# Extra matmuls behind each piece of two stages, in the two steps that fill a pipeline of samples

## The chip, the cores and the metric

The kernel runs on one core of a Trainium2 chip. The metric is the device time of one execution in microseconds (us), the median of several runs. Of the engines, TensorE (PE, its weight loads PEld) multiplies matrices into the eight banks of PSUM, VectorE (DVE), ScalarE (ACT) and GpSimd (POOL) work element by element, and SyncE (SP) issues the transfers.

## The reference

Sixteen samples `x` (256 rows of 128) pass through two layers of a decoder, each with attention, cross attention and a feed-forward part, and after each of the six parts the row is normalised (`x = layernorm(x + part(x))`). The kernel calls the six parts A to F:

```python
x = _layernorm(x + _L0_attn_ref(x, ...))            # A: windowed attention over 32 neighbours, and 64 pooled latents
x = _layernorm(x + _L0_xattn_ref(x, ctx_1024, ...)) # B: three rounds of slot attention on 1601 context rows, then a GRU
x = _layernorm(x + _L0_ffn_ref(x, ...))             # C: attention of 16 heads with two of 8 experts
x = _layernorm(x + _L1_attn_ref(x, ...))            # D: a selective scan over the 256 rows, 16 states
x = _layernorm(x + _L1_xattn_ref(ctx_1024, x, mask_BxS2_bf1, ...))  # E: context attends to x
x = _layernorm(x + _L1_ffn_ref(x, ...))             # F: the best of 8 experts
```

All of it is in float32; the samples do not depend on each other.

## The kernel before

The samples run through three chains: A and B, then C and D, then E and F. In one *step* each chain works on another sample: while the first chain has sample n, the second has n-1 and the third n-2. So the first step (named `"a"`) has only the first chain, the second (`"ac"`) has two, then thirteen steps (`"ace"`, a loop on the hardware) have all three, and `"last"`, `"ce"` and `"e"` empty the pipeline. These are 18 steps. A step ends when all engines have reported and SyncE has opened the next one (`end_step`, L2034 on; `step_sync`).

Each chain is written, for each engine, as a Python generator: between two `yield`s lies one *piece*, some instructions that belong together, with the semaphore waits at its head. `weave` (L127) sets the order in which the pieces of the chains stand on an engine, from a table of turns (`TURNS`, L24) for each kind of step: `"a2 c2 a1"` is two pieces of the first chain, two of the second, one of the first. An engine runs its instructions in that order. In step a there is one chain, and its pieces stand one behind the other.

The pieces of the first chain on TensorE are 91 a step (`a_tensor` and `b_tensor`):

- A, 30 pieces: transposes of the sample (L414), projections (L419 to L430), then per tile of queries a block of scores (L398, with the mask added by a matmul of 96x512 bf16, L399), the transposes of the probabilities (L474), the products with the values (L479, with gates L481 and L482), and a transpose of the result (L405).
- B, 61 pieces: transposes of the context (L794) and the sample (L800), then three iterations. Each has a query (L761, and a mean by a matmul, L764, two pieces), seven groups of scores (L771) of two context tiles each, seven groups of products (L780) that stand two groups behind the scores, and the GRU: L816, L820 and L821, L825 and L826.

A group of scores waits until ScalarE has taken the exponentials of the group before (L972), since there is one bank for them. The context's load for the next sample is issued by SyncE when the last products (L780) of B's third iteration are done (`step_sync`, `B.2.u_p6`), and the step ends no earlier than that load.

PSUM's eight banks are split: two for the first chain (`pa`), three for the second (`pc`), three for the third (`pf`). `d_sel` is a constant of D, 96 partitions, 32 blocks of 128 columns, bf16.

Of the kernel before, what the change touches and what calls it, by code (L numbers as in the profile page):

```python
# [23 lines left out]
TURNS = {  # L24
    "a": {
        "tensor": "",
        "vector": "",
        "scalar": "",
        "pool": "",
    },  # L30
    "ac": {
        "tensor":
# [94 lines left out]
def weave(turns, **parts):  # L127

    for turn in turns.split():
        if turn[0] in parts:  # L130
            for _ in range(int(turn[1:])):
                next(parts[turn[0]], None)
    for part in parts.values():
        for _ in part:
            pass
# [36 lines left out]
def build(nc, w, out, known):  # L172

    ctx = ExitStack()
    with ctx:
        def sb(name, shape, dt=F32):
            return ctx.enter_context(nc.sbuf_tensor(name, shape, dt))
# [17 lines left out]
        pa, pc, pf = banks[:, 0:2, :], banks[:, 2:5, :], banks[:, 5:8, :]  # L195
# [786 lines left out]
        def b_scalar(a):  # L982
            z = SB
            for part, (lo, hi) in enumerate(((0, 8 * P), (8 * P, SC))):
                yield
                a.wait_ge(*at(f"B.pT_p{part}"))
                mark(a, "scalar", a.activation(z.pT[:, lo:hi], pa[:, :, :].rearrange("p b c -> p (b c)")[:, 0:hi - lo], ACT.Copy), "B.pT" if part else "B.pTa")
            yield
            b_query_scalar(a, 0)
            for r in range(ITERS):  # L990
                k = f"B.{r}"
                for g in range(MP):
                    yield
                    b_exponentials(a, k, g)
                yield
                a.wait_ge(*at(f"{k}.uT_p"))
                mark(a, "scalar", a.activation(z.uT, pa[:, 1, 0:S], ACT.Copy), f"{k}.uT")
                yield
                b_sigmoid(a, k, 0)
                yield  # L1000
                b_sigmoid(a, k, 1)
                yield
                b_tanh(a, k)
                if r + 1 < ITERS:
                    yield
                    b_query_scalar(a, r + 1)
            yield
            norm_scalar(a, "B", 0)
# [369 lines left out]
        d_sel = sb("d_sel", [96, 2 * DS, P], BF16)  # L1378
# [392 lines left out]
        def e_tensor(pe):  # L1771
            z = SE
            for k in range(len(E_FILLS)):
                yield
                e_fill(pe, k)
            yield
            for k in range(len(E_FILLS) - 3, len(E_FILLS)):
                pe.wait_ge(*at(f"E.f{k}"))
            for n in range(NU + 1):
                for c in range(EG):  # L1780
                    if n < NU and c < EP:
                        yield
                        e_scores(pe, n, c)
                    if n >= 1:
                        yield
                        e_transposes(pe, n - 1, c)
                        if c >= 1:
                            yield
                            e_products(pe, n - 1, c - 1)
                if n >= 1:  # L1790
                    yield
                    e_products(pe, n - 1, EG - 1)
            for i in range(TT):
                yield
                pe.wait_ge(*at("E.oT0" if i else f"E.att{NU - 1}"))
                for h in range(EH):
                    m = pe.transpose(pf[:, h // 4, P * (h % 4):P * (h % 4) + P], z.o[:, h, i, :], ident[:, :])
                m.then_inc(*done("tensor", f"E.oT_p{i}"))
                yield
                pe.wait_ge(*at(f"E.oT{i}"))  # L1800
                for h in range(EH):
                    m = pe.matmul(pf[:, 2, P * i:P * i + P], z.oT[:, i, h, :], e_vo[:, h, :], start=h == 0, stop=h == EH - 1)
            m.then_inc(*done("tensor", "E.y_p"))
# [150 lines left out]
        def f_tensor(pe):  # L1954
            z = SF
            yield
            pe.wait_ge(*at("E.x1"))
            for i in range(TT):
                m = pe.transpose(pf[:, 0, P * i:P * i + P], X[2][:, i, :], ident[:, :])
            m.then_inc(*done("tensor", "F.xT_p"))  # L1960
            yield
            pe.wait_ge(*at("F.xT"))
            for i in range(TT):
                pe.matmul(pf[:, 0, S + P * i:S + P * i + P], XT[2][:, P * i:P * i + P], f_wg[:, :], start=True, stop=False)
                m = pe.matmul(pf[:, 0, S + P * i:S + P * i + P], ones_row[:, :], f_bg[:, :], start=False, stop=True)
            m.then_inc(*done("tensor", "F.l_p"))
            def experts(i):
                if i:
                    pe.wait_ge(*at("F.sel0"))
                for k in range(2):  # L1970
                    m = pe.matmul(pf[:, 1 + k, :], XT[2][:, P * i:P * i + P], f_we[:, 4 * k:4 * k + 4, :], start=True, stop=True)
                m.then_inc(*done("tensor", f"F.h_p{i}"))

            yield
            experts(0)
            yield
            pe.wait_ge(*at("F.hot"))
            for i in range(TT):
                m = pe.transpose(pf[0:FE, 0, P * i:P * i + P], z.hot[:, i, :], ident[:, :])
            m.then_inc(*done("tensor", "F.hotT_p"))  # L1980
            yield
            pe.wait_ge(*at("F.hotT"))
            for i in range(TT):
                m = pe.matmul(pf[:, 0, S + P * i:S + P * i + P], z.hotT[0:FE, i, :], f_be[:, :], start=True, stop=True)
            m.then_inc(*done("tensor", "F.b_p"))
            yield
            experts(1)
# [54 lines left out]
        def ab_tensor(pe, first):  # L2042
            yield from a_tensor(pe, first)
            yield from b_tensor(pe)
# [5 lines left out]
        def ab_scalar(a):  # L2050
            yield from a_scalar(a)
            yield from b_scalar(a)

        def cd_tensor(pe):
            yield from c_tensor(pe)
            yield from d_tensor(pe)
# [13 lines left out]
        def ef_tensor(pe):  # L2070
            yield from e_tensor(pe)
            yield from f_tensor(pe)
# [15 lines left out]
        def of(names, **parts):  # L2088
            return {name: part for name, part in parts.items() if name in PARTS_OF.get(names, names)}

        def step_tensor(pe, names):
            marks.begin()
            weave(TURNS[names]["tensor"], **of(names, e=ef_tensor(pe), c=cd_tensor(pe), a=ab_tensor(pe, names == "a")))

        def step_vector(v, names):
            marks.begin()
# [133 lines left out]
        @block.tensor  # L2230
        def _(pe):
            pe.wait_ge(s_id, 4)
            pe.wait_ge(s_weights, WEIGHTS_LOADED)
            b_setup_tensor(pe)
            c_setup_tensor(pe)
            e_setup_tensor(pe)
            pe.wait_ge(*at("setup.end"))
            for names in STEPS:
                if names == "ace":
                    with pe.Fori(0, FULL):  # L2240
                        step_tensor(pe, names)
                        end_step(pe, "tensor")
                else:
                    step_tensor(pe, names)
                    if names != STEPS[-1]:
                        end_step(pe, "tensor")
# [79 lines left out]
```

## Time and profile before

| | us |
|---|---|
| median of 3 runs (5994.39 to 6000.59) | 5999.01 |
| the profiled execution's own time | 5998.36 |
| its span, from the first to the last instruction | 5996.4 |
| busy in the span: PE / DVE / ACT / POOL | 5182.8 / 4369.9 / 2909.1 / 1467.2 |
| setup ends, step a begins | 64 |
| step ac begins | 297 |
| the first step with three chains begins | 585 |

The profile is of one execution. A busy TensorE is not TensorE at its peak: the profile also has the clock that the throttle granted it, and over the span its mean was 0.927 of full speed. Matmuls are pipelined and their ends are modelled, so the time from one start to the next is the better measure. In the timeline, instructions of one kind that follow each other are merged, and an idle time before them stands in brackets with what ended it. A float32 matmul shows as two instructions, a transpose as one.

### The profile page before, as it was taken

The numbers are of one execution on the slowest core, as the hardware profiler recorded it, in microseconds if no ns is written. First come the engines' busy times: TensorE is split into PE (matmuls) and PEld (weight loads), VectorE is DVE, ScalarE is ACT, GpSimd is POOL, SyncE is SP. The second block draws the span as 40 slices with busy tenths as digits, with TensorE's granted clock in tenths as the row PEclk, the third lists the DMA queues.
The fourth block names the chain that finished last, engine by engine and source line by source line (L and its number), as shares of the span: only waits on it lengthen the run. The fifth ranks groups of instructions, "written<-read, shape, count | busy, mean of one in ns | idle before, by whom it ended". The sixth has DMA issues, their size and how long they took to land.

```text
span 5996.4 us, 85301 instructions
## 1 busy us (share of the span) xinstructions
PE 5182.8 (86%) x31072; PEld 3934.0 (66%) x31072; DVE 4369.9 (73%) x9792; ACT 2909.1 (49%) x6658; POOL 1467.2 (24%) x417
## 2 busy tenths in 40 slices
PE   4576998979899897989989798998979889898977
PEld 3454776757677575767757576775757667675655
DVE  3367787877778787787878778687777868777653
ACT  1233554545455454545545455554545556454433
POOL 1032231313123131312313131231213223232310
PEclk6778998989899898999989899998989999998999
DMA  1000000000000000000000000000000000000000
GB/s 40 8 5 8 1 6 10 1 15 1 15 1 1 15 1 15 1 15 1 1 15 1 15 1 14 3 1 15 1 15 1 12 5 1 15 1 8 1 8 2
DMA packets 76765, 45.04 MB, mean 8 GB/s; under 512 B 7306, under 2 KB 75892, under 8 KB 76276
## 3 DMA queue, kind: packets, MB, share of 16 engines
q1 hardware_dynamic: 76276, 38.76, 2.4%
q8 instruction: 278, 4.55, 0.3%
q14 instruction: 211, 1.73, 0.1%
HBM read 36.65 MB, written 2.10 MB: 6 GB/s over the span
## 4 chain that ended last, share of the span: by engine, by line
PE 60%; DVE 21%; issue 6%; DMA 5%; ACT 5%; POOL 2%; SPq 1%; DVEq 0%; ACTq 0%
PE ps L1768 11%; PE ps L1758 11%; DMA area<-in_ctx 5%; PE ps L1748 5%; PE ps L771 4%; PE ps L1145 3%; PE ps L780 3%; PE ps L398 3%; PE ps L1491 2%; PE ps L479 2%; DVE area L1816 2%; DVE area L1537 1%; DVE area L505 1%; DVE area L504 1%; PE ps L1137 1%
## 5 line engine op out<-in xcount | busy, mean ns | idle before, releaser
L1346 POOL TENSOR_TENSOR area<-area 128x2048 f32<-128x2048 f32 x128 | 576.3, 4503 | 2279.0 <-DVE area L1197 1250.7
L1758 PE MATMUL ps<-area 128*128 128x128 f32 (+1 forms) x7680 | 1027.7, 279 | 24.8 <-DVE area L1833 23.7
L1768 PE MATMUL ps<-kvT,area 128*128 128x512 f32 (+1 forms) x2048 | 998.5, 569 | 37.4 <-DVE area L1816 35.4
L1816 DVE CUSTOM_DVE_ANT_0 area<-ps,area 128x512 f32<-128x512 f32 (+1 forms) x1024 | 696.2, 680 | 439.9 <-PE ps L1768 433.3
L1758 PEld LDWEIGHTS ps<-area 128*128 128x128 f32 (+1 forms) x7680 | 941.1, 193 | 73.6 <-DVE area L1833 47.5
L1902 ACT ACTIVATE area<-ps 128x512 f32<-128x512 f32 (+1 forms) x1024 | 583.4, 570 | 726.1 <-PE ps L1748 723.2
L1748 PEld LDWEIGHTS ps<-ident,area 128*128 128x128 f32 (+1 forms) x3840 | 462.0, 142 | 393.8 <-issue 181.3
L1748 PE MATMUL ps<-ident,area 128*128 128x128 f32 (+1 forms) x3840 | 601.8, 277 | 43.2 <-ACT area L1894 26.2
L1613 POOL TENSOR_TENSOR area<-area 128x1024 f32<-128x1024 f32 x128 | 300.9, 2372 | 1162.5 <-ACT area L1574 604.9
L1362 POOL TENSOR_TENSOR area<-area 128x2048 f32<-128x2048 f32 x96 | 465.7, 4858 | 313.3 <-DVE area L1279 118.0
L1894 ACT ACTIVATE area<-area 128x1857 f32<-128x1857 f32 x256 | 471.6, 1842 | 78.8 <-DVE area L1821 78.8
L972 ACT ACTIVATE area<-ps,area 128x256 f32<-128x256 f32 (+1 forms) x624 | 290.6, 473 | 445.9 <-DVE area L933 372.8
L771 PE MATMUL ps<-area 128*128 128x256 f32 (+1 forms) x1248 | 356.2, 406 | 41.7 <-ACT area L972 28.1
L1320 ACT ACTIVATE c_prob<-ps,area 128x256 f32<-128x256 f32 x512 | 237.6, 469 | 293.5 <-DVE area L1266 292.4
L1768 PEld LDWEIGHTS ps<-kvT,area 128*128 128x128 f32 x2048 | 319.6, 192 | 85.8 <-DVE area L1816 68.0
L780 PEld LDWEIGHTS ps<-area 128*128 128x128 f32 (+1 forms) x2496 | 347.5, 206 | 42.1 <-DVE area L925 24.1
L780 PE MATMUL ps<-area 128*128 128x129 f32 (+1 forms) x2496 | 363.1, 292 | 7.6 <-DVE area L925 7.4
L933 DVE TENSOR_REDUCE area<-ps 128x2 f32<-128x512 f32 (+1 forms) x336 | 217.2, 646 | 201.4 <-PE ps L771 195.8
L1222 DVE TENSOR_REDUCE area<-area 128x256 f32<-128x2048 f32 x128 | 291.7, 2279 | 54.8 <-POOL area L1362 54.6
L1145 PEld LDWEIGHTS ps<-area,c_probT 128*128 128x128 f32 x2048 | 257.6, 194 | 87.2 <-ACT c_probT L1328 58.9
L1537 DVE TENSOR_TENSOR_SCAN area<-area 128x1024 f32<-128x1024 f32 x128 | 295.9, 2311 | 3.3 <-ACT area L1597 2.0
L1145 PE MATMUL ps<-area,c_probT 128*128 128x64 f32 x2048 | 270.9, 276 | 27.6 <-ACT c_probT L1328 26.9
(381 smaller groups left out, 9260.4 us busy)
## 6 DMA issues: line engine op xcount, KB each, us to landing
area<-in_ctx SPq DMA_DIRECT2D x32, 768.0 KB
e_mask<-in_mask_BxS_bf SPq DMA_DIRECT2D x16, 200.1 KB, 3.2
X<-in_x SPq DMA_DIRECT2D x16, 128.0 KB, 2.1
out<-X SPq DMA_DIRECT2D x16, 128.0 KB, 2.0
area<-in_ctx SPq DMA_DIRECT2D x32, 32.5 KB
kvT<-in_L_ffn_Wq SPq DMA_DIRECT2D x1, 512.0 KB
area<-in_L_ffn_Wk SPq DMA_DIRECT2D x1, 512.0 KB
f_we<-in_L_ffn_We SPq DMA_DIRECT2D x1, 512.0 KB
```

Source lines behind the costliest of these rows:

```text
L771: o = pe.matmul(pa[0:rows(m), 0, S * (m % 2):S * (m % 2) + S], z.pT[:, P * m:P * m + rows(m)], z.qk, start=True, stop=True)
L780: o = pe.matmul(pa[:, 1, S * j:S * j + P + 1], z.att[0:rows(m), m % B_RING, P * j:P * j + P], z.pw[0:rows(m), m % B_RING, :], start=m == 0 ...
L1145: m = pe.matmul(pc[:, 2, CD * i:CD * i + CD], ct_[h % 2][:, j, P * i:P * i + P], z.v[:, j, h % 8, :], start=j == 0, stop=j == TT - 1)
L1346: mark(g, "pool", g.tensor_tensor(z.e.rearrange("p (h d e) -> p h d e", h=4, e=CE), over(z.mix[:, i, 4 * j:4 * j + 4, :].unsqueeze(2), [P, ...
L1362: mark(g, "pool", g.tensor_tensor(to, weights, heads, ALU.mult), f"C.prodo{n}")
L1537: mark(v, "vector", v.tensor_tensor_scan(z.s[j].rearrange("p n t -> p (n t)"), z.dA[j].rearrange("p n t -> p (n t)"), z.s[j].rearrange("p ...
L1748: m = pe.transpose(pf[0:erows(t), 1, P * (t % 4):P * (t % 4) + P], SE.s[o % 2][:, P * t:P * t + erows(t)], ident[:, :])
L1758: m = pe.matmul(pf[:, 2, 0:P], SE.pT[g % E_RING][0:erows(t), t % 4, :], SE.kv[0:erows(t), t, :], start=t == 0, stop=t == ET - 1)
L1768: pe.matmul(pf[:, 0, 0:hi - lo], SE.q[:, h, P * i:P * i + P], kvT[0][:, lo:hi], start=True, stop=True)\
L1816: mark(v, "vector", v.tensor_tensor_reduce(out=z.s[n % 2][:, lo:hi], in0=pf[:, 0, 0:hi - lo], in1=z.neg[:, lo:hi], scale=1.0, scalar=z.mx[ ...
L1894: mark(a, "scalar", a.activation(z.s[o % 2], z.s[o % 2], ACT.Exp, bias=z.nmx[:, h, i:i + 1], accum_out=z.rs[:, h, i:i + 1]), f"E.exp{o}")
L1902: mark(a, "scalar", a.activation(z.pT[g % E_RING][:, 0:n_t, :].rearrange("p t q -> p (t q)"), pf[:, 1, 0:P * n_t], ACT.Copy), f"E.pT{g}")
```

## The change

In the steps `"a"` and `"ac"` the first chain's generator on TensorE is wrapped. After each `yield` of it, so behind each of its pieces and once ahead of the first, two matmuls are issued: both with the same 96x128 weights from `d_sel`, with 512 columns of `d_sel` each, bf16, into bank 0 of `pf`, which belongs to the third chain. That chain does not run in these steps, nothing reads the bank, and the matmuls signal nothing. They need `d_sel`, which is ready since the setup. Other steps and other engines keep their instructions.

```diff
+        def warmed(pe, part):
+            for _ in part:
+                for k in (0, 4):
+                    pe.matmul(pf[:, 0, :], d_sel[:, 0, :], d_sel[:, k:k + 4, :], start=True, stop=True)
+                yield
...
         def step_tensor(pe, names):
             marks.begin()
-            weave(TURNS[names]["tensor"], **of(names, e=ef_tensor(pe), c=cd_tensor(pe), a=ab_tensor(pe, names == "a")))
+            ab = ab_tensor(pe, names == "a")
+            weave(TURNS[names]["tensor"], **of(names, e=ef_tensor(pe), c=cd_tensor(pe), a=warmed(pe, ab) if names in ("a", "ac") else ab))
```

The new matmuls stand ahead of the waits of the piece that follows. On TensorE, at the query of B's first iteration in step a (L761 and L764 are its two pieces):

```order
 L800 MATMUL ps<-ident,X 128x128 x2
+L2059 MATMUL ps<-d_sel 128x512 x2
 L761 MATMUL ps<-area,b_A 128x256
+L2059 MATMUL ps<-d_sel 128x512 x2
 L764 MATMUL ps<-area,b_mean 128x256
```

A pair now stands between the two pieces of the query, which followed each other directly. On TensorE at the end of the same iteration, from the last scores to the last products:

```order
 L771 MATMUL ps<-area 65x256
-L780 MATMUL ps<-area 128x129 x8
+L2059 MATMUL ps<-d_sel 128x512 x2
+L780 MATMUL ps<-area 128x129 x4
+L2059 MATMUL ps<-d_sel 128x512 x2
+L780 MATMUL ps<-area 128x129 x4
+L2059 MATMUL ps<-d_sel 128x512 x2
 L816 MATMUL ps<-area,b_hhT 128x256 x2
+L2059 MATMUL ps<-d_sel 128x512 x2
 L780 MATMUL ps<-area 128x129 x2
+L2059 MATMUL ps<-d_sel 128x512 x2
```

Four pairs now stand between the last scores and the last products. On TensorE in step ac, in the middle of A (L1145 and L1137 are pieces of C):

```order
 L482 MATMUL ps<-a_ro,area 96x128
-L1145 MATMUL ps<-area,c_probT 128x64 x4
-L398 MATMUL ps<-area 96x512
-L399 MATMUL ps<-a_maskb,identb 96x512
-L398 MATMUL ps<-area 96x512
-L399 MATMUL ps<-a_maskb,identb 96x512
+L2059 MATMUL ps<-d_sel 128x512 x2
+L1145 MATMUL ps<-area,c_probT 128x64 x4
+L398 MATMUL ps<-area 96x512
+L399 MATMUL ps<-a_maskb,identb 96x512
+L398 MATMUL ps<-area 96x512
+L399 MATMUL ps<-a_maskb,identb 96x512
```

A pair behind a piece of A stands here ahead of a piece of the other chain.

## Rows read from the trace of the kernel before

**Rows 1.** Windows by step: us, busy us (instructions) of each engine, granted clock, DMA share, GB/s
```profile
64.00:170.00 106.00, 69.22 (x250) 44.66 (x250) 34.92 (x85) 17.47 (x33) 0.00 (x0) 0.53 0.03 8
170.00:283.00 113.00, 70.26 (x293) 52.60 (x293) 36.13 (x102) 33.61 (x108) 0.00 (x0) 0.74 0.00 1
297.00:584.00 287.00, 207.98 (x971) 149.40 (x971) 204.99 (x364) 107.94 (x294) 90.11 (x24) 0.77 0.02 7
584.00:935.00 351.00, 316.25 (x1937) 242.08 (x1937) 271.18 (x610) 181.31 (x416) 89.93 (x24) 0.95 0.03 7
```
**Rows 2.** Windows of short stretches: stage A, stage B, step ac
```profile
109.20:112.50 3.30, 0.68 (x4) 0.21 (x3) 2.44 (x2) 0.00 (x0) 0.00 (x0) 1.00 0.00 0
...
215.00:232.00 17.00, 10.58 (x25) 7.16 (x26) 4.96 (x12) 3.95 (x14) 0.00 (x0) 0.50 0.00 0
232.10:252.40 20.30, 12.12 (x72) 9.74 (x70) 6.61 (x19) 7.60 (x23) 0.00 (x0) 1.00 0.00 1
...
372.00:382.10 10.10, 9.51 (x31) 5.90 (x32) 4.17 (x6) 1.08 (x5) 0.00 (x0) 0.50 0.00 0
...
402.70:426.50 23.80, 18.95 (x84) 15.15 (x84) 16.25 (x35) 6.46 (x19) 8.02 (x2) 0.50 0.01 1
```
**Rows 3.** Timeline of TensorE in step a, second iteration of B
```profile
216.10 1.22 PE L761 MATMUL ps<-area,b_A 128*128 128x256 f32 x2 [6.01 <-DVE area L902]
217.11 1.06 PE L764 MATMUL ps<-area,b_mean 128*128 128x256 f32 x2
...
227.53 2.07 PE L771 MATMUL ps<-area 128*128 128x256 f32 x4 [1.83 <-ACT area L972]
...
231.44 1.40 PE L771 MATMUL ps<-area 128*128 128x256 f32 x4
...
237.64 1.13 PE L771 MATMUL ps<-area 128*128 128x256 f32 x4 [0.94 <-ACT area L972]
...
240.61 0.65 PE L771 MATMUL ps<-area 128*65 128x256 f32 x2 [0.94 <-ACT area L972]
...
244.17 0.61 PE L780 MATMUL ps<-area 65*128 65x129 f32 x4
```
**Rows 4.** Chain that ended last, around the end of step a: start, us, what
```profile
283.48 13.57 DMA area<-in_ctx
```
**Rows 5.** Timeline of TensorE, bf16 matmuls at both levels: start, us, line, tiles, shape
```profile
107.31 0.63 PE L399 MATMUL ps<-a_maskb,identb 96*96 96x512 bf16 x1
107.73 1.72 PE L398 MATMUL ps<-area 128*96 128x512 f32 x2
...
504.01 0.38 PE L1470 MATMUL ps<-d_bc,d_sel 96*128 96x256 bf16 x2
504.23 0.38 PE L1440 MATMUL ps<-d_bc,d_sel 96*128 96x256 bf16 x2
```
**Rows 6.** Timeline of TensorE in step a, stage A
```profile
65.61 2.07 PE L419 MATMUL ps<-XT,a_w 128*128 128x256 f32 x4 [0.58 <-DVE XT L525]
67.62 1.12 PE L423 MATMUL ps<-XT,a_wg 128*64 128x256 f32 x2
...
112.30 1.32 PE L474 MATMUL ps<-ident,area 96*96 96x96 f32 x8 [2.62 <-DVE area L505]
...
130.27 0.40 PE L405 MATMUL ps<-ident,area 96*128 96x96 f32 x1
...
176.89 1.22 PE L761 MATMUL ps<-area,b_A 128*128 128x256 f32 x2 [0.52 <-DVE area L872]
```
**Rows 7.** Timeline of TensorE in step ac
```profile
297.32 0.68 PE L414 MATMUL ps<-ident,X 128*128 128x128 f32 x2 [3.75 <-SPq L2142]
...
469.62 0.69 PE L820 MATMUL ps<-ident,area 128*128 128x128 f32 x2 [8.10 <-DVE area L890]
```
**Rows 8.** Timeline of TensorE in the setup, transposes of one shape
```profile
40.66 0.42 PE L1067 MATMUL ps<-ident,area 128*128 128x128 f32 x1
...
47.10 0.27 PE L1072 MATMUL ps<-ident,area 128*128 128x128 f32 x1
```

## The prediction

> **What bounds the kernel now.** I first cut the trace into the stretches of the steps. Step a (64 to 297 us) has one sample in flight, step ac (297 to 584 us) two, and the first of the sixteen later steps is shown for comparison [rows 1]. What to see there: in the steady step TensorE is busy 316 of 351 us at a mean granted clock of 0.95, so the added matmuls could do nothing for it, and it gets none. In step a the mean is 0.53 in stage A and 0.74 in stage B, in step ac 0.77. The clock has two levels, 1.2 and 2.4 GHz, so a mean of 0.77 over 287 us means 2 x 0.23 x 287 = 132 us at the low one. That is what the change can win from.
>
> Second, the clock in short stretches [rows 2]. In stage A it reached the high level only for a few us, after the four matmuls of a block of scores, and fell again in the wait that follows. In each of B's three iterations it was low from the query on until the products had joined the scores, then high for some 20 us, and it fell in the 6.01 us in which TensorE waits for the GRU's elementwise work [rows 3]. In step ac it was low in stretches where TensorE was nearly always busy (9.51 of 10.10 us): being busy alone did not raise it.
>
> Third, the chain that ended last: the load of the next context is issued when the last products of B's third iteration are done, takes 13.57 us and ends step a [rows 4]. So whatever delays those products delays the step one to one, and the GRU behind them is covered.
>
> **The price of a pair.** After each piece of A and B two matmuls of 96x512 bf16 run, 91 pairs a step, 182 in all. The mask's matmul has that shape: 107.31 to 107.73 us, 0.42 us at the low clock. At the high clock two of half the width take 504.01 to 504.23 us, which is 0.22 us for one of full width [rows 5]. A pair is thus 0.85 us low, 0.44 us high: 80 to 155 us of TensorE in all, of which only what does not fit into waits counts. TensorE runs in order, so a pair that outlasts the wait behind it delays the next piece.
>
> **Stage A in step a.** Of 30 places most have a wait of 0.74 us or more, which with the 0.2 us by which a matmul's modelled end lies behind the next one's possible start (0.63 against 0.42 us for L399) holds a pair. Too short are: L405 behind the products, twice, with no wait (0.85 us each; the first is shown), L423 with none (0.7 us), and eight places with waits of 0.32 to 0.58 us, of which the first and the last are shown (together 1.7 us) [rows 6]. Sum +4.1 us. Against it, a pair in the wait of 2.62 us behind each of five blocks of scores [rows 6] should raise the clock more often and hold it over the eight transposes behind; these take about 1.3 us low, so 0.65 us each, -3 us.
>
> **Stage B in step a, per iteration.** The query's second matmul follows the first without a wait (L761, L764): +0.85 us. The first two groups of scores wait 1.8 us each, so the pair is free there. The third group is the first with products behind it: 227.53 to 231.44 us without an idle moment. Two pairs at the low clock would add 1.7 us less about 0.3 us of gaps, and the clock rises on the way: +1.0 us. Later groups wait 0.94 us at the high clock (L771 at 237.64); two pairs are 0.88 us: nothing. At the end scores, two groups of products, b_hhT and the last products follow each other from 240.61 to 244.17 us [rows 3]: four pairs, 1.76 us, less 0.4 us of gaps: +1.3 us. The pair behind the GRU's matmuls lies in the 6.01 us. Together 3.15 us, three times: +9.5 us. I do not count on an earlier rise: between the query and the third group TensorE would still wait in each group, and it stayed low in denser stretches [rows 2].
>
> **Step a: 4.1 - 3 + 9.5 = +10.6 us**, passed on by the context's load.
>
> **Step ac.** The pair ahead of the first transpose cannot use the 3.75 us before it, since that wait ends with the step's opening [rows 7]; it and the next one delay C's transpose too: +1.5 us. In A's middle, 355 to 411 us, 14 pairs stand between pieces that follow each other directly: 14 x 0.44 = 6.2 us, two thirds on the path, since both chains need TensorE there: +4 us. For it the low stretches 372 to 382 and 402.7 to 411 us may now be held high: some 18 us of nearly solid TensorE work halve, half of that on the path: -5 us. B's first iteration ends in a wait of 8.10 us for VectorE, which is busy with C [rows 7]: 0. The second costs about 1 us, most of its waits being for ScalarE and VectorE; the third has low groups and D's sums between: query 0.85, a group 0.85, end 1.3: +3 us. Scattered low stretches around 480 us held high: -1 us. Sum +3.5 us, and this is the softest term: if all 91 pairs came to 0.63 us (0.85 in 46% of the time, 0.44 in the rest), they would be 57 us; with none on the path it is 0 less what the clock gives. I take the value near the rows that show waits on other engines, since VectorE is as busy as TensorE here (205 and 208 us of 287) [rows 1].
>
> **Sum.** The profiled execution took 5998.36 us (span 5996.4), 0.65 us under the median of 5999.01. 5998.4 + 10.6 + 3.5 = 6012.5; the gaps are rough, I say 6012 us, +0.2%. VectorE, ScalarE, GpSimd and the queues issue what they did.
>
> Do transposes raise the clock? Sixteen in a row in the setup took 0.42 us each and, when the next came, 0.27 us [rows 8]: the clock had risen after them. The Trainium skill (TensorE: Matmul & The Clock Gate, Part 4: PE-mode transpose) says the high clock does not engage for transposes, because they are not counted as activity like other matmuls. By that rule my -3 us in stage A would be lost and the sum 6015; the trace here disagrees with it, so I keep the term.
>
> **Rivals.**
> 1. *The pairs fit (20%).* The waits hold more than I allow and step ac stays paced by VectorE; what is left is L405 and the queries, 3 us: 6001. For it: 205 us of VectorE in ac. Against it: places with no wait at all, such as L764.
> 2. *The clock stays high (13%), faster.* The pair in each wait of 2.0 to 2.6 us of stage A is enough to keep the granted clock at 1.0 from the first block of scores on. Then of 69 us of busy TensorE in stage A [rows 1], some 56 on the path, half goes: -28 us. Nine low groups in B go from 3.91 to 2.97 us: -8.5, with +5.5 for queries and ends at the high price. In ac the 132 us hold 95 us of work, 48 us are saved, half on the path, -24, and 40 us of pairs come back to a third, +13. Sum -42: 5956 us. It decides itself at 112 to 126 us: does the clock hold over the waits? Against it: in the high stretches behind blocks of scores it fell within one wait. The Trainium skill (same page, Why this matters for your kernels) advises leaving no idle gaps between bursts so that the throttle does not return; by this advice this rival is what happens, and the trace agrees insofar as every fall shown follows a wait.
> 3. *Step ac pays in full (12%).* Two chains share TensorE, and each pair also pushes the other chain's piece: half of the 57 us lands on the path, 5998 + 10.6 + 28 = 6037.
> 4. *My forecast (55%)*: 6004 to 6022.
>
> That the matmuls change nothing but TensorE's order is sure: nobody reads their bank and they signal nobody.
>
> **How the numbers follow.** A difference below 0.2% (12 us) is about what a measurement of this kernel can tell from no change. Slower by more: the upper two thirds of the forecast (36%) and rival 3 (12%), 48%. Within: the rest of the forecast (19%) and most of rival 1 (18%), 37%. Faster: rival 2 and a little of rival 1, 15%. The range, 5988 to 6034, holds the forecast, rival 1, half of rival 3 and the weak end of rival 2.
>
> **What would show it.** Right: the context load of step a starts 8 to 13 us later than 283.5 us; L764 starts 1.9 us instead of 1.0 us behind L761; the group that starts an iteration's products takes about 5 us; the clock of stage B is still low at each query; from step ac's end to the program's end nothing changes. Wrong: the mean clock of stage A above 0.75, or the context load earlier than now (rival 2); L764 near its old distance (rival 1); step ac longer by over 15 us (rival 3).

## The result, and the profile after

The changed kernel takes 5969.53 us (median of 11 runs, 5956.70 to 5986.93) against 6000.72 us before (11 runs, 5994.39 to 6012.42): ratio 0.9948, 95% interval 0.9937 to 0.9959. It is 0.5% faster; the prediction was 6012 us, range 5988 to 6034. The profiled execution took 5964.76 us, span 5962.8 us.

The windows by step of the changed kernel, which answer to [rows 1]:

```profile
63.00:162.00 99.00, 77.66 (x310) 44.58 (x310) 35.29 (x86) 17.48 (x33) 0.00 (x0) 0.67 0.03 9
162.00:279.00 117.00, 93.20 (x398) 61.35 (x399) 35.88 (x100) 33.65 (x108) 0.00 (x0) 0.79 0.00 1
295.00:584.00 289.00, 231.93 (x1153) 153.96 (x1153) 206.04 (x364) 108.29 (x294) 90.20 (x24) 0.85 0.02 7
```

Each window covers its stage. The granted clock rose in all of them, 0.53 to 0.67 in stage A, 0.74 to 0.79 in B, 0.77 to 0.85 in step ac. Yet step a begins at 63.61 us (64.37 before), step ac at 295.96 (297.32), the first three-chain step at 584.32 (584.78): the two steps that were changed are 0.3 us longer together (520.7 against 520.4). The gain lies where no instruction was changed. The thirteen three-chain steps, before and then after:

```profile
584.50:5153.50 4569.00, 4092.42 (x25181) 3138.22 (x25181) 3530.17 (x7930) 2357.64 (x5408) 1168.36 (x312) 0.95 0.03 7
```
```profile
584.50:5120.50 4536.00, 4093.45 (x25181) 3138.68 (x25180) 3531.55 (x7930) 2358.98 (x5408) 1168.67 (x312) 0.95 0.03 7
```

33 us less, with the same instructions, the same busy time and the same clock. So it was idle time. The view of waits (us in total, times, the longest) names it. Before:

```profile
PE ps L414 <- issue: 130.4, 24, 8.5
...
DVE XT L525 <- PE ps L414: 38.2, 14, 3.6
```

After:

```profile
PE ps L414 <- issue: 97.1, 12, 8.7
...
DVE XT L525 <- PE ps L414: 6.4, 6, 3.1
```

"issue" is a wait for nothing that the profile shows. 24 waits became 12, 33.3 us went, and VectorE's copy of the transposed sample (L525) no longer waits for them. The chain that ended last shows one place, the first return to the loop's start. Before (start, us, what):

```profile
932.01 0.06 SPq L2142
932.07 3.92 issue
935.99 0.47 PE ps L414
936.46 2.77 issue
939.23 0.37 PE ps L414
939.60 2.54 PE ps L1705 x12
```

After:

```profile
928.70 0.06 SPq L2151
928.76 4.46 issue
933.22 0.69 PE ps L414 x2
933.90 2.56 PE ps L1705 x12
```

SyncE opens the step (L2142, L2151), then some 4 us pass in which TensorE has nothing to wait for, and before the change another 2.77 us between the first transpose and the second. This second wait is there in all 12 returns to the loop's start before (2.45 to 3.14 us) and in none after.

Before, one packet of the instruction queue q8, which experiment 7 shows to be TensorE's, moves in each of the two waits (932.6 to 936.0 us, then 936.2 to 939.3 us; packets, MB, share):

```profile
q8 instruction: 1, 0.02, 2.4%
...
q8 instruction: 1, 0.02, 2.2%
```

In the whole program it moves 278 packets, 4.55 MB together, 16.4 KB each. The changed kernel moves 281: three more, for 727 more instructions on TensorE (728, and one wait less).

### The profile page after: what moved, and what is told of

It reads as the page before. It is cut to its first block, busy times and chain, and to the rows that moved or that the text cites. A ratio compares the mean times of both kernels' runs of the same rounds, so it can differ in the third digit from the quotient of the medians.

```text
span 5962.8 us, 86028 instructions
## 1 busy us (share of the span) xinstructions
PE 5242.9 (88%) x31436; PEld 3949.7 (66%) x31436; DVE 4372.5 (73%) x9792; ACT 2911.1 (49%) x6658; POOL 1467.7 (25%) x417
## 4 chain that ended last, share of the span: by engine, by line
PE 61%; DVE 21%; DMA 5%; issue 5%; ACT 5%; POOL 2%; SPq 1%; DVEq 0%; ACTq 0%
PE ps L1768 11%; PE ps L1758 11%; DMA area<-in_ctx 5%; PE ps L1748 5%; PE ps L771 4%; PE ps L780 3%; PE ps L1145 3%; PE ps L398 3%; PE ps L1491 2%; PE ps L479 2%; DVE area L1816 2%; DVE area L505 1%; DVE area L504 1%; DVE area L1537 1%; POOL area L1362 1%
## 5 line engine op out<-in xcount | busy, mean ns | idle before, releaser
L1222 DVE TENSOR_REDUCE area<-area 128x256 f32<-128x2048 f32 x128 | 291.8, 2280 | 57.9 <-POOL area L1362 57.7
L1145 PEld LDWEIGHTS ps<-area,c_probT 128*128 128x128 f32 x2048 | 254.8, 192 | 85.9 <-ACT c_probT L1328 58.1
L1197 DVE TENSOR_REDUCE area<-area 128x256 f32<-128x2048 f32 x128 | 291.5, 2277 | 5.3 <-POOL area L1346 5.3
```

What stands on the lines that cost most here:

```text
L1145: m = pe.matmul(pc[:, 2, CD * i:CD * i + CD], ct_[h % 2][:, j, P * i:P * i + P], z.v[:, j, h % 8, :], start=j == 0, stop=j == TT - 1)
```

## The experiments

Three theories. **Place**: the program's instructions are brought in stretches of fixed size; after a jump back to the loop's start TensorE needs the stretch that holds the start, and, where that start lies at a stretch's end, at once the next one. The 364 matmuls, 728 instructions with their weight loads, stand ahead of the loop and moved it away from such an end. **Clock**: the added matmuls hand the loop another clock. **Fill**: they gain in steps a and ac themselves.

### 1. Only the place is changed

```diff
             pe.wait_ge(s_id, 4)
+            for _ in range(432):
+                pe.wait_ge(s_id, 4)
```

 Theory place: the wait of 2.5 to 3.1 us between the two transposes (L414) at 12 starts of the loop goes, 12 x 2.75 = 33 us, and nothing else changes: 5968 us, step a 232.9 and step ac 287.5 us long as before. Theory clock (the added matmuls leave the clock in another state at the loop's entry, which carries on) and theory fill (the added matmuls gain in steps a and ac themselves): the waits stay, 6000 us.

Measured: 5969.73 us, ratio 0.9940 (0.9927 to 0.9954), the changed kernel's time with none of its matmuls. The waits (fence below) are those of the changed kernel, step a is 230.3 us long and ac 289.5. Theories clock and fill are out as causes of the gain.

```profile
PE ps L414 <- issue: 96.9, 12, 8.5
...
DVE XT L525 <- PE ps L414: 5.1, 7, 3.2
```

### 2. All matmuls, and the place put back

```diff
             pe.wait_ge(s_id, 4)
+            for _ in range(83):
+                pe.wait_ge(s_id, 4)
```

> The changed kernel with 40 more instructions that wait for nothing at TensorE's start, so that the loop stands again where it stands in the kernel before, counted in stretches of 256 instructions. All added matmuls stay. Theory place: the 12 waits of 2.5 to 3.1 us between the two transposes (L414) come back, 5969.5 + 33 = 6002 us, so that the matmuls by themselves are worth nothing that can be measured. Theory clock and theory fill: 5970 us, no such wait.

Measured: 6000.30 us, ratio 1.0004 (0.9995 to 1.0013). The waits are back, and between the same two transposes (timeline of TensorE below). With the place as before, 182 pairs of matmuls are worth nothing, to within 0.13%. The trace counts 768 instructions more on TensorE than before, 728 of the matmuls and 40 that wait; 768 is three times 256.

```profile
PE ps L414 <- issue: 128.1, 24, 8.4
...
DVE XT L525 <- PE ps L414: 37.5, 14, 3.6
```
```profile
1285.44 0.47 PE L414 MATMUL ps<-ident,X 128*128 128x128 f32 x1 [8.26 <-issue]
1288.51 0.37 PE L414 MATMUL ps<-ident,X 128*128 128x128 f32 x1 [2.60 <-issue]
```

### 3. Matmuls in stage A of step a alone

The edit (its first part is shown) also adds waits, as in experiment 2, that put the loop where the changed kernel has it.

```diff
+        def ab_filled(pe, names):
+            part = a_tensor(pe, names == "a")
+            yield from warmed(pe, part) if names == "a" else part
+            yield from b_tensor(pe)
```

> The added matmuls stand only behind the pieces of stage A in step a (31 of the 182 pairs), and instructions that wait for nothing put the loop where it stands in the changed kernel. Theory place: 12 waits are gone as in the changed kernel, 5968 us less what stage A gains: from the sample's first transpose to the first transpose of the context (L794) 98.7 us as in the changed kernel instead of 106.2, while stage B keeps 39.2 and 38.5 us for its first two iterations, so the context's load starts near 276 us instead of 281.3, and the time is near 5961 us. Rival: stage A's gain is eaten by stage B's first iteration, whose clock starts lower without the matmuls: 5967 us. Theory clock without place: 6000 us or more, since few of the matmuls are left.

Measured: 5964.76 us, ratio 0.9933 (0.9919 to 0.9946), which cannot be told from experiment 1: the median is 5 us lower, but the intervals overlap, and it lies between the expectation (5961) and its rival (5967). Stage A took 102.6 us, not 98.7, step a 229.3 us and step ac 290.3. In the seven profiles without matmuls stage A takes 103.2 to 106.2 us, and in the three with pairs at all 182 places 98.7 to 99.4. Its length goes with the granted clock of the stage: 106.2 us at 0.53 (before), 103.2 at 0.60 (experiment 5), 102.6 at 0.63 here, 98.7 at 0.67 (changed kernel). So part of the 7.5 us from before to after is a spread that the kernel has without matmuls too.

### 4. No return at all

On VectorE, ScalarE, GpSimd and TensorE (shown):

```diff
-                    with pe.Fori(0, FULL):
+                    for _ in range(FULL):
```

> The kernel before with the thirteen three-chain steps written out one behind the other on TensorE, VectorE, ScalarE and GpSimd (SyncE keeps its loop), so that these engines have no return to a loop's start; no added matmul. Theory place: both waits at the loop's start are waits for instructions that have to be brought in. The second transpose's wait goes (12 x 2.75 = 33 us), and of the first one, 8.1 us, about 3.3 us go too, which is what VectorE waits there (3.4 to 4.3 us) less the opening of the step: 12 x 3.3 = 40 us; 6000.7 - 73 = 5928 us. Rival: the first wait is the step's opening alone, and only the second goes: 5968 us. If neither wait has to do with the loop's return: 6000 us.

Measured: 5917.34 us, ratio 0.9863 (0.9848 to 0.9879). All waits for "issue" ahead of L414 are gone; what is left there is the opening of the step by SyncE, as in step ac [rows 7], now 15 times:

```profile
PE ps L414 <- SPq L2142: 62.6, 15, 5.8
```

The timeline at one of these starts: the last work of a step ends at 1273.38 us, and 0.41 us later TensorE begins the next. In experiment 1 (second fence) this took from 1280.72 to 1284.62 us, 3.9 us.

```profile
1272.78 0.60 DVE L290 TENSOR_SCALAR handed<-res,lnt 128x128 f32<-128x128 f32 x2
1273.79 0.68 PE L414 MATMUL ps<-ident,X 128*128 128x128 f32 x2 [4.08 <-SPq L2142]
1273.85 0.29 DVE L1838 COPY X<-handed 128x256 f32<-128x256 f32 x1 [0.47 <-SPq L2142]
```
```profile
1280.12 0.60 DVE L290 TENSOR_SCALAR handed<-res,lnt 128x128 f32<-128x128 f32 x2
1284.62 0.69 PE L414 MATMUL ps<-ident,X 128*128 128x128 f32 x2 [7.77 <-issue]
1284.96 0.30 DVE L1838 COPY X<-handed 128x256 f32<-128x256 f32 x1 [4.24 <-issue]
1287.66 1.26 PE L419 MATMUL ps<-XT,a_w 128*128 128x256 f32 x4
```

So the first wait was mostly the return as well, and the rival (the opening alone) falls. 80 us are gone where 73 were expected. This version is faster than both kernels.

### 5. The end of a stretch some instructions further on

As experiment 1, with 488 in place of 432.

> The kernel before with 244 instead of 216 instructions that wait for nothing at TensorE's start, no added matmul: the end of the stretch of 256 instructions then lies 12 instructions further into the loop than in the kernel before, among the twelve transposes (L1705) that follow the two of L414, instead of between those two. Theory place, with the second stretch arriving about 3.3 us after the loop's first instruction (between the two transposes it was 2.5 to 3.1 us late): the wait moves to L1705, where some 1.9 us of work lie ahead of it, so 1.3 us of it are left, the projections behind (L419) start that much later, and the time is 5968 + 12 x 1.4 = 5985 us. Rival: only the sample's own transposes matter, and a wait further on is hidden: 5968 us. Second rival: any boundary so close to the start costs the full wait: 6000 us.

Measured: 5995.32 us, ratio 0.9994 (0.9985 to 1.0003). The wait moved where it should (timeline): five of the twelve transposes run, then 1.42 us pass, then the other seven. Twelve instructions more are the second transpose's matmul, five transposes with their weight loads, and one weight load.

```profile
1629.15 0.69 PE L414 MATMUL ps<-ident,X 128*128 128x128 f32 x2 [8.14 <-issue]
1629.63 1.27 PE L1705 MATMUL ps<-ident,area 128*128 128x128 f32 x5
1632.33 1.65 PE L1705 MATMUL ps<-ident,area 128*128 128x128 f32 x7 [1.42 <-issue]
1633.78 1.81 PE L419 MATMUL ps<-XT,a_w 128*128 128x256 f32 x4
```

In all returns together:

```profile
PE ps L1705 <- issue: 17.4, 12, 1.8
```

The waits are of the size expected, 1.45 us each, and half as long as before, so the second rival (the full wait) falls, though by the time alone it was nearer. The median is 25.6 us above experiment 1, not 17, and the traces show where the other 8 us lie: in the clock, which the expectation left out. In experiment 1 the fourteen transposes run without a break at the low level (granted clock 0.50 from 1284.70 to 1287.60 us), and the clock rises at the four projections behind them (0.80 from 1287.60 to 1288.90 us). Here the wait interrupts the transposes, and the projections are still low (0.54 from 1633.70 to 1635.50 us): L419 takes 1.78 to 1.92 us at each of the 12 returns, against 1.03 to 1.92, on average 1.20, in experiment 1. That is 0.7 us a return, 8 us in all. No run was made on this alone.

### 6 and 7. Matmuls without a loop, and one engine without a loop

Experiment 6 is the changed kernel with the edit of experiment 4:

> The changed kernel, all 182 pairs, with the thirteen three-chain steps written out one behind the other on TensorE, VectorE, ScalarE and GpSimd. Where there is no return to a loop's start, the place of the instructions can do nothing, and the difference to the written-out kernel without pairs (5917.3 us) is what the pairs are worth. Theory place: nothing or about 1 us of loss, 5916 to 5921 us. Theory fill: the pairs gain by themselves, below 5912 us; theory pay, as predicted: 14 us more, 5931 us.

Measured: 5912.59 us, ratio 0.9856 (0.9841 to 0.9871), whose interval overlaps that of experiment 4. Steps a and ac come to 521.1 us, against 519.8 without matmuls. The time lies between two of the expectations, but the two steps got no shorter: the 6 us between the two spans are in the last three steps, which nothing here changes and which take 842 to 849 us in profiles with matmuls and in profiles without.

Experiment 7 has the edit of experiment 4 on TensorE alone:

> The kernel before with the thirteen steps written out on TensorE alone; the other engines keep their loops. Theory place: TensorE's two waits go, but VectorE still waits 3.4 to 4.3 us at its own return (L1838), and the copy that follows the sample's transposes (L525) stands behind it in VectorE's order, 1.3 us after its start. So only the second wait counts, as where the loop was shifted: 5966 us. Rival: TensorE's return alone sets the step's start: 5923 us.

Measured: 5953.93 us, ratio 0.9923 (0.9909 to 0.9936), 12 us less than expected, and 15.8 us less than experiment 1. VectorE's wait at its own return stays (L1838 below), as expected. But TensorE now does the twelve transposes (L1705) inside that wait, and the projections (L419) begin 1.8 us behind VectorE's first copy at all 12 returns. In experiment 1 it was 2.70 to 4.05 us, on average 3.5 (2.70 at the return shown in experiment 4). So they begin 1.7 us sooner, 12 times 20 us, of which most is seen in the time.

```profile
1625.26 0.68 PE L414 MATMUL ps<-ident,X 128*128 128x128 f32 x2 [4.28 <-SPq L2142]
1625.74 2.60 PE L1705 MATMUL ps<-ident,area 128*128 128x128 f32 x12
1628.33 0.29 DVE L1838 COPY X<-handed 128x256 f32<-128x256 f32 x1 [3.48 <-issue]
1630.14 1.13 PE L419 MATMUL ps<-XT,a_w 128*128 128x256 f32 x4 [1.80 <-DVE XT L525]
```

The instruction queues tell whose they are: with TensorE alone written out, q8 falls from 278 packets to the 247 below, which it also has with all four written out (experiment 4), while the other one, q14, keeps its 211 here and falls to 168 there.

```profile
q8 instruction: 247, 4.05, 0.3%
```

### 8 and 10. The dose

```diff
-                for k in (0, 4):
+                for k in (0, 4, 8, 12):
```

> The changed kernel with four matmuls instead of two at each of the 182 places (the loop again stands clear of the end of a stretch: 84 instructions ahead of it). If the matmuls only cost where nothing covers them: stage B of step a, which lost 6 us by the pairs, loses about 6 more, step ac 3 to 5 more, stage A keeps its gain of 5: 5969.5 + 10 = 5980 us. Rival: with twice the work the clock holds over the waits, stage A comes under 90 us, and steps a and ac together get shorter than the 520 us of the kernel before: below 5960 us.

Measured: 5991.98 us, ratio 0.9981 (0.9972 to 0.9990), 22 us above the changed kernel where 10 were expected. Windows of stage A, stage B and step ac:

```profile
63.30:166.00 102.70, 87.46 (x371) 49.66 (x372) 36.11 (x91) 17.47 (x33) 0.00 (x0) 0.72 0.03 8
166.00:288.00 122.00, 104.50 (x526) 66.95 (x524) 35.60 (x98) 33.60 (x108) 0.00 (x0) 0.94 0.00 1
303.30:607.60 304.30, 259.72 (x1333) 170.01 (x1331) 208.03 (x362) 108.82 (x294) 89.91 (x24) 0.89 0.02 6
```

The clock was nearly full in stage B (0.94), and the steps still became longer, 240.0 and 304.2 us. Stage A took 102.6 us at 0.72, longer than with two at 0.67. For stage B, which took 115.7 us from the first query to the last products (111.8 with pairs, 105.9 before), the timeline shows why: two groups of scores in a row in its second iteration, at the high clock:

```profile
227.19 1.03 PE L771 MATMUL ps<-area 128*128 128x256 f32 x4
230.68 1.03 PE L771 MATMUL ps<-area 128*128 128x256 f32 x4
```

3.49 us from one to the next, with no idle moment before them. Before, at the high clock, it was 2.97 us with a wait of 0.94 for ScalarE in it (237.64 to 240.61, [rows 3]). Where step ac lost its 16 us was not looked into.

One matmul a place, in the written-out kernel (`for k in (0,)`):

> The written-out kernel with one matmul instead of two at each of the 182 places. Steps a and ac together took 519.8 us written out without matmuls, 521.1 with two at a place, 544.2 with four (in a loop). If clock and cost balance at every dose: 520 to 521 us for the two steps and 5913 to 5918 us in all. Rival: one at a place already raises the clock and nearly always fits into the waits: the two steps come to 515 us or less, and the time under 5912 us.

Measured: 5914.99 us, ratio 0.9858 (0.9841 to 0.9875); steps a and ac take 524.8 us, 4 more than expected, and the rival's gain is not there.

| matmuls at a place | steps a and ac, us |
|---|---|
| none (seven profiles) | 515.9 to 522.2 |
| one | 524.8 |
| two (changed kernel, experiments 2 and 6) | 520.7, 521.2, 521.1 |
| four | 544.2 |

No dose makes them shorter than they are without.

### 9. Sixteen instructions

As experiment 1, with 32 in place of 432.

> The kernel before with only 16 instructions that wait for nothing at TensorE's start, no added matmul: the end of the stretch that lay between the loop's two first transposes then lies just ahead of the loop. Theory place: the wait goes as with 216, no wait at L1705 either, 5969 us. Rival: 216 worked for another reason than the end of a stretch at this place (for instance a later end that also moved): 5980 to 6001 us.

Measured: 5969.89 us, ratio 0.9947 (0.9932 to 0.9961). Sixteen instructions do what 728 did. The instruction queue agrees: 266 packets here,

```profile
q8 instruction: 266, 4.36, 0.3%
```

against 278 before, 12 fewer, one for each return. This fits a stretch of which only the last few instructions were used and which is no longer fetched. (With 216 it is 279 packets: there the old stretch holds 44 of the loop's instructions, and the next one is there in time.)

### 11. The return ahead of the wait

```diff
-                        step_tensor(pe, names)
-                        end_step(pe, "tensor")
+                        begin_step(pe, "tensor")
+                        step_tensor(pe, names)
+                        end_step(pe)
```

`begin_step` has the wait for the opening, which `end_step` no longer has; so on all four, with the shift of experiment 1.

> The kernel before, shifted by 216 instructions as in the first experiment, with the wait for a step's opening moved from the end of a step to the head of the next, so that in the loop each engine returns to the loop's start before it waits for the opening, and what the return has to bring in comes while the others still work. TensorE is done about 4 us ahead of the opening, so its return costs nothing, as where it alone was written out (5954 us). VectorE's last work ends only 0.4 to 0.8 us ahead of the opening, so its return, 3.4 to 4.3 us, shrinks by that: 12 x 0.6 = 7 us. Theory place: 5947 to 5954 us. Rival: the opening itself, not the return, is what the engines wait for: 5969 us.

Measured: 5948.53 us, ratio 0.9906 (0.9890 to 0.9921), as expected. TensorE's 12 waits for "issue" are waits for the opening again (SPq, 15 times, 76.3 us). VectorE still stands 3.1 to 3.7 us ahead of L1838 at its 12 returns, so most of its own return is not hidden. Of what writing the loop out brings beyond the shift (52 us), two fifths are had without longer code.

## Why the prediction was wrong

**The step that failed** is what the sum puts at nothing: "from step ac's end to the program's end nothing changes". Step ac's end to the span's end took 5411.6 us before and 5378.5 after: -33.1 us, of the -33.6 of the whole span. The steady steps were looked at as a window of busy time and clock [rows 1], and dismissed since the change puts nothing into them; but it puts 728 instructions ahead of them, and their place was part of their time. Experiments 1 and 2 show this from both sides, 5 and 9 that it hangs on a few instructions. The clue was in the profile of before, on top of TensorE's waits: 24 waits for "issue" at a loop with 12 returns, two each. The two steps that the sum did count came to +0.3 us where it has +14.1; their terms follow.

**Stage A, +1.1 us**: it became shorter instead, 106.2 to 98.7 us. The mechanism was right: behind a pair in the wait, the eight transposes run at the high clock, 0.87 us where [rows 6] have 1.32,

```profile
106.74 0.87 PE L474 MATMUL ps<-ident,area 96*96 96x96 f32 x8 [2.19 <-DVE area L505]
```

and so do the scores of some blocks, which the term left out; so the doubt about transposes that the prediction weighed does not apply here. But without pairs, profiles have 103.2 to 106.2 us, with pairs everywhere 98.7 to 99.4, and experiment 3 has 102.6: the term is -1 to -7, and not steady.

**Stage B, +9.5 us**: right in kind, too large. From the first query to the last products it took 105.9 us before and 111.8 after, +6.0. In the timeline of the changed kernel, which answers to [rows 3], L764 starts 1.87 us behind L761 (1.9 predicted), and the group that starts the products takes 5.30 us (220.01 to 225.31; 5 predicted). The first iteration lost only 0.7 us, not 3.15.

```profile
208.66 1.22 PE L761 MATMUL ps<-area,b_A 128*128 128x256 f32 x2 [5.58 <-DVE area L902]
...
210.53 1.06 PE L764 MATMUL ps<-area,b_mean 128*128 128x256 f32 x2
...
220.01 2.08 PE L771 MATMUL ps<-area 128*128 128x256 f32 x4 [0.98 <-ACT area L972]
...
225.31 1.28 PE L771 MATMUL ps<-area 128*128 128x256 f32 x4
...
228.43 1.13 PE L771 MATMUL ps<-area 128*128 128x256 f32 x4
...
231.40 1.13 PE L771 MATMUL ps<-area 128*128 128x256 f32 x4
```

**Step a, +10.6 us**: the context's load, which answers to [rows 4], starts 2.2 us earlier, not 8 to 13 later (step a itself begins 0.8 us earlier, so 1.4 us of it are the step's):

```profile
281.29 13.58 DMA area<-in_ctx
```

**Step ac, +3.5 us**: 288.4 against 287.5 us, +0.9, less than profiles without matmuls in this step differ by (286.0 to 290.3).

**The rivals.** Rival 1 was nearest in its outcome for the two steps (about no change), but not in its mechanism: L764 did move, and what B lost A gained. Rival 2's time, 5956 us, is near the result, but its sign, a stage A above 0.75, did not come (0.67), so the nearness is luck. With experiment 8 its reason falls for stage B too: with four matmuls at a place the clock came to 0.94 there, and the stage took 10 us longer than before. The Trainium skill (TensorE: Matmul & The Clock Gate, Why this matters for your kernels) advises leaving no idle gaps between bursts. The trace agrees as to the clock, and not as to the time: a group that is paced by VectorE's and ScalarE's work on its one bank takes 2.97 us at the high clock with a wait in it or with matmuls in it (228.43 to 231.40), and what the matmuls add elsewhere eats what the clock gives.

## What to carry to other kernels

A change ahead of a hardware loop also moves the loop's instructions: read the waits for "issue" at the loop's start before and after, and compare a change with the old kernel at the same place, as experiment 2 does, before giving its gain to what it was made for. Where each return costs microseconds, write a short loop out, or return while the engine would wait anyway. A higher clock shortened stage A here, up to two matmuls a place, and not stage B, where at the high clock a group waits for the other engines; what brings the clock up has to be paid for too, and in these two steps the one ate the other.

## What was not expected of the hardware

A return to a loop's start costs TensorE some 4 us here, and VectorE 3.4 to 4.3 us (L1838, 12 times); and a second fetch, if the loop begins within a few instructions of the end of a 256-instruction stretch, adds 2.45 to 3.14 us, since the second packet moved only behind the first. The Trainium skill (Runtime: NRT & Kernel Launch, Instruction fetch mechanics) says that instructions are refilled in blocks of 16 KiB, 256 of them, that a taken branch to an instruction outside the window forces a fetch before execution continues, and that crossing from block to block is mostly hidden. The packets here (16.4 KB) and the three times 256 of experiment 2 agree with the first, and so do the counts: three packets more for 727 more instructions, six more (284) in experiment 8 for 1455. The waits agree with the second: they are gone in experiment 4. The third holds in the straight code of experiment 4, where no wait of this kind is left ahead of the matmuls, and not just behind a return. That the fetch itself is what lies in these waits is read from the packets and from what the place does; no row names it.
